# Reordering splits, residuals and low parts in a one-layer vision tower

**Profiler page.** The page is one execution under the profiler, slowest core; times in us unless marked ns, Lnnn a source line. Parts: engine busy times, 40 slices in busy tenths (PEclk is TensorE's granted clock), DMA queues, the critical chain, the costliest instruction groups (busy, mean ns, idle before and its releaser), DMA issues.

```text
span 118.3 us, 2123 instructions
## 1 busy us (share of the span) xinstructions
PE 104.3 (88%) x705; PEld 94.7 (80%) x705; DVE 83.2 (70%) x248; ACT 59.0 (50%) x134; POOL 42.1 (36%) x49
## 2 busy tenths in 40 slices
PE   5999963999999899972983899999999999999970
PEld 2589843888988598752983799999999999999970
DVE  2037598539199969618999998798799566668860
ACT  2201818769855197115744275276463665555400
POOL 8200000725993667600739997890000000000000
PEclk9999999589999999998599557999999999999997
DMA  3999926995000000000000000000001000000002
GB/s 61 400 340 382 305 80 184 374 382 198 0 3 3 6 0 0 0 0 0 6 0 0 0 0 0 3 0 6 0 0 67 0 6 0 0 0 3 0 0 86
DMA packets 4256, 8.55 MB, mean 72 GB/s; under 512 B 513, under 2 KB 1926, under 8 KB 4246
## 3 DMA queue, kind: packets, MB, share of 16 engines
q1 hardware_dynamic: 3782, 7.56, 18.9%
q10 hardware_dynamic: 432, 0.79, 1.7%
q0 software_dynamic: 32, 0.08, 0.2%
HBM read 7.98 MB, written 0.44 MB: 71 GB/s over the span
## 4 chain that ended last, share of the span: by engine, by line
PE 61%; DVE 19%; DMA 8%; issue 4%; ACT 2%; SPq 2%; DVEq 0%
PE bank L867 27%; DMA win_s<-win 8%; PE bank L1079 7%; PE bank L964 5%; PE bank L1083 5%; DVE xn L594 2%; PE bank L935 2%; DVE x_s L736 2%; PE bank L1037 2%; DVE st L573 2%; SPq L291 2%; DVE gmhl L746 2%; PE bank L1082 2%; PE bank L1081 2%; PE bank L982 1%
## 5 line engine op out<-in xcount | busy, mean ns | idle before, releaser
L537 ACT ACTIVATE x_s<-bank,pk 128x256 f32<-128x256 f32 (+1 forms) x36 | 18.0, 499 | 19.9 <-PE bank L867 19.7
L746 DVE TENSOR_TENSOR gmhl<-x_s,gmhl 128x256 fp32r<-128x256 f32 (+1 forms) x54 | 23.8, 468 | 5.2 <-ACT gmhl L545 4.9
L867 PE MATMUL bank<-xth,w_h 128*128 128x256 f32 (+1 forms) x72 | 23.6, 329 | 0.0
L545 ACT ACTIVATE gmhl<-x_s 128x256 fp32r<-128x256 f32 (+1 forms) x36 | 15.6, 437 | 12.3 <-DVE x_s L736 12.3
L1079 PE MATMUL bank<-w_hl,gmhl 128*128 128x384 f32 x56 | 19.5, 379 | 2.4 <-POOL w_hl L340 2.4
L867 PE MATMUL bank<-xtl,w_h 128*128 128x256 f32 (+1 forms) x72 | 21.1, 306 | 0.0
L1083 PE MATMUL bank<-w_hl,gmhl 128*128 128x192 f32 (+1 forms) x75 | 20.1, 268 | 0.0
L736 DVE TENSOR_TENSOR x_s<-bank,x_s 128x256 f32<-128x256 f32 (+1 forms) x36 | 16.2, 452 | 2.5 <-PE bank L1037 2.5
L867 PEld LDWEIGHTS bank<-xth,w_h 128*128 128x128 f32 x72 | 14.6, 202 | 0.8 <-ACT x_s L537 0.4
L1083 PEld LDWEIGHTS bank<-w_hl,gmhl 128*128 128x128 f32 (+1 forms) x75 | 15.2, 202 | 0.0
L867 PEld LDWEIGHTS bank<-xtl,w_h 128*128 128x128 f32 x72 | 14.6, 202 | 0.0
(11 more groups left out here) (134 smaller groups left out, 225.4 us busy)
## 6 DMA issues: line engine op xcount, KB each, us to landing
stage<-w SPq DMA_DIRECT2D x6, 384.0 KB, 5.4
stage<-w SPq DMA_DIRECT2D x6, 288.0 KB, 7.0
x_s<-xt SPq DMA_DIRECT2D x3, 384.0 KB, 6.8
win_s<-win SPq DMA_DIRECT2D x1, 768.0 KB, 9.1
tokw_s<-tokw ACTq DMA_DIRECT2D x2, 288.0 KB, 4.1
x_s<-xt SPq DMA_DIRECT2D x3, 192.0 KB, 4.2
out<-h_s SPq DMA_DIRECT2D x4, 96.0 KB, 1.7
pkl<-late SPq DMA_DIRECT2D x1, 192.0 KB, 10.4
```

The costliest lines, as they stand in the source:

```text
L537: nc.scalar.activation(ge[:, i % GE_RING, :w], bank[6 + i % 2][:, :w], ACT.Gelu, bias=par_s[:, P_B1 + j:P_B1 + j + 1]).then_inc(gelu_done, 1)
L545: nc.scalar.activation(gmhl[:, i % RING, :w], gm[:, i % GE_RING, :w], ACT.Copy).then_inc(gmh_done, 1)
L746: last = v.tensor_tensor(gmhl[:, i % RING, dst], gm[:, i % GE_RING, src], gmhl[:, i % RING, src].bitcast(f32), ALU.subtract)
L867: last = mm(dst, a, b, start=start and k == 0, stop=stop and k == len(terms) - 1)
```

**Starting point.**

| | us |
|---|---|
| median of 3 runs | 119.36 (119.12 to 120.06) |
| the profiled execution | 120.45 |
| its span in the trace | 118.3 |
| TensorE (PE) busy | 104.3 (88%) |
| VectorE (DVE) busy | 83.2 (70%) |
| ScalarE (ACT) busy | 59.0 (50%) |
| GpSimd (POOL) busy | 42.1 (36%) |
| TensorE's share of the chain that ended last | 61% |

**Reference program.**

```python
h = tok(x, W, b)                                  # 16x16 patches, 768 -> 192, plus bias
n = layernorm(h)
x_proj, z, v1, v2 = split(n @ w_in + b_in, 4)     # 192 -> 768
filt = (sin(t * f / 64) @ w_filt + b_filt).T      # one filter per channel, length of the sequence
y = conv(x_proj, filt) * v1 * v2 * silu(z)
h = h + (y + conv3(n)) @ w_out + b_out
n = layernorm(h)
probs = softmax(n @ router_w + router_b)          # 8 experts, the two largest kept
h = h + sum_e gates[:, e] * (gelu(n @ w1[e] + b1[e]) @ w2[e] + b2[e])   # hidden width 288
```

**Patch.** On ScalarE, the second piece of w2 is rounded after gelu 1 instead of gelu 3, and the first piece of w1 is rounded after tile 2 of the first layernorm instead of ahead of it. On GpSimd, the first low part of w2 waits until the first chunk's gate values are ready, and the fourth low part of w1 and the second of w2 come ahead of the inverse deviations of tiles 2, 3 and 4. On VectorE, the splits of tiles 1 and 2 move in front of the embedding of tile 3 and the normalisation of tile 3, and the residuals of tiles 2 to 4 move from step 1 of the experts to in front of the copy of the first chunk's transposed gates. No operation is added or taken away, but for the one wait.

```diff
-W2_STEPS = {3: 1, 6: 2, 8: 3, 10: 4, 12: 5}
+W2_STEPS = {1: 1, 6: 2, 8: 3, 10: 4, 12: 5}
@@ GpSimd
             exponentials(0)
+            pool.wait_ge(ghl_ready, 3)
             low_w2(0)
+            low_w1(3)
+            low_w2(1)
             inverse_deviation(1, 2)
             inverse_deviation(1, 3)
-            low_w1(3)
             inverse_deviation(1, 4)
-            low_w2(1)
             low_w1(4)
@@ ScalarE
             deviation(3)
-            high_w1(0)
             cut_tile(0, 2, tr_done, 2)
             keep(2, 2)
+            high_w1(0)
             load_table(ACT.Silu)
@@ VectorE, first layernorm
             cut(0, 0)
+            cut(0, 1)
             embed(3)
+            cut(0, 2)
             normalise(0, 3, h_s)
-            cut(0, 1)
             embed(4)
-            cut(0, 2)
             normalise(0, 4, h_s)
@@ VectorE, experts
             gate_values(0)
+            residual(2)
+            residual(3)
+            residual(4)
             gates_down(0)
...
-                if i == 1:
-                    residual(2)
-                    residual(3)
-                    residual(4)
```

**Estimate beforehand.** The prediction took TensorE, waiting on other engines and then running slowly, to bound the kernel where the change acts. It summed 2.4 + 0.9 - 1.0 = 2.3 us, plus 1.5, to 3.8 us less: 115.5 us, range 113.3 to 117.6.

**After the run.** New time over old: 0.960, so faster.

The changed kernel takes 115.15 us (median; 114.21 to 115.41), the kernel before, timed beside it, 119.71 us (119.12 to 120.33): a ratio of 0.960, 95% interval 0.953 to 0.968. Of the kernel before, 44 more executions were timed later, in two groups with medians of 119.29 and 119.14 us; against these 115.15 us is 4.0 to 4.1 us less, and not 4.6. The profiled execution took 115.29 us with a span of 113.1 us, 5.2 us less than the 118.3 us of before.

What follows compares the result with a forecast made beforehand.

Steps and rivals of the forecast that it cites:

- TensorE's 2.4 us wait for the second w2 piece goes: Between 61.8 and 64.1 us TensorE waits for w2's second low part, made late by GpSimd; making it earlier saves 2.4 us.
- Half speed costs 3 us in 6: After its gaps TensorE's clock is about 0.5; some 6 us of this costs about 3 us, half counted as gain, 1.5 us.
- A wait of about 1 us reappears at the third w2 piece: TensorE would wait about 1 us for the third w2 piece, still behind two w1 pieces; subtracted as 1.0 us.
- VectorE keeps being held up: While GpSimd works, VectorE stays held up, as in its 3.02 us subtraction; a drawback given no size in the sum.
- The residuals give 0.9 us: Residuals (0.88 us) run before the gates' copy, where VectorE idles, so the first down products start about 0.9 us sooner.
- The splits at the start give nothing: First projection moves up almost 2 us, but the next transpose waits for the normalised fourth tile: 0.2 us either way.
- The sum: Wait, residuals and new wait make 2.3 us; with 1.5 us for half speed, 3.8 us less in all.
- The strongest case for no gain: GpSimd-stretched VectorE low parts become the limit, third w2 wait equals the second's, clock falls: 119.2 us; within 1% given 0.08.

**Why the prediction was right in its number and wrong in its main step.**

The forecast was 115.5 us, and 115.15 us was measured. **The main cause of the gain is that GpSimd's subtractions no longer hold up VectorE, which sets the time while the experts start.** This is about the stretch from VectorE's copy of the first chunk's gates to its first work on the second chunk's router products. With GpSimd's new order alone (and the rounding on ScalarE that it needs) it fell from 22.30 to 18.27 us, 4.03 of the 4.78 us that the whole change takes from it, and the kernel's median fell from 119.29 to 116.32 us. With everything but this order the median was 118.24 us. The stretches are from one trace of each kernel, and the whole times gained up to 1.3 us less than they say.

- *TensorE's 2.4 us wait for the second w2 piece goes, and the time falls by 2.4 us.* The wait went, but it wasn't what set the time. In the kernel before, with 2.12 us of products of zeros in that wait, TensorE was never slow afterwards, and the stretch took 1.11 us less. With only the w2 piece made early, the wait was gone and the stretch 2.29 us shorter, where this step and the next would have given 3.9 us. With only the w1 piece made early it fell by 2.62 us, although the w2 piece kept its place. The wait went there too: 1.5 us of it came from VectorE's delay, and the rest was hidden by a TensorE that was itself at half speed for longer.
- *Half speed costs 3 us in 6, of which half comes back, 1.5 us.* The granted clock of 0.50 was real, but VectorE was busy without a gap at the same time (6.00 of 6.00 us). A slow TensorE cost what VectorE waited for it: 1.10 us before the second router values. The Trainium skill, "TensorE: Matmul & The Clock Gate", section "What's actually happening", has the 1.2 GHz level as the clock of an idle array. The trace of the kernel before agrees, as the clock fell behind its waits of 2.3 and 2.4 us; but with GpSimd's order alone changed it stayed at 1.00 behind a wait of 2.3 us. In either case a lower clock costs time only where TensorE is what others wait for.
- *A wait of about 1 us reappears at the third w2 piece.* It did: 0.75 us. It should not have been subtracted, since VectorE was the limit there too: it was busy 12.89 of the 13 us from 56 to 69 us.
- *VectorE keeps being held up.* This is the step that failed. It stood in the prediction as a drawback that stays, without a price. The hold-ups of its low parts and normalisations in the stretch in fact fell by 2.80 us (12.74 to 9.94 us for the same thirteen instructions), the largest term of all. The rows to price it were there: 1.15 us for a low part and 1.03 us for a normalisation beside a w1 piece that was to move, against 0.42 and 0.34 us without one, and 3.02 us for the one beside the w2 piece. Making the w1 piece early, and nothing else, took 1.42 us out of VectorE's stream.
- *The residuals give 0.9 us.* Right in size: with everything but GpSimd's order changed the stretch was 0.79 us shorter. They gave it because 0.88 us of work left VectorE's full stream for a gap of 2.17 us. TensorE did start its down products 0.84 us sooner after the gates' copy, but it wasn't the limit.
- *The splits at the start give nothing, 0.2 us either way.* The mechanism is as said: the first projection came about 2 us sooner, and 1.9 us of waiting for the normalised fourth tile followed. With the splits alone the medians were 119.18 us and, for the kernel before, 119.14 us; the ratio, 0.992 (0.986 to 0.998), leaves a small gain open, which no trace shows.
- *The sum.* It was 2.4 + 0.9 - 1.0 + 1.5 = 3.8 us. What the traces show is 2.80 (hold-ups) + 0.88 (residuals) + 1.10 (router products) = 4.78 us in that stretch, and 4.56 us between the medians (4.0 to 4.1 us against the later timings of the kernel before). The number was near because terms of the wrong engine happened to be as large.
- *The strongest case for no gain, VectorE as the limit, at 119.2 us.* Its premise was true, its conclusion was not: VectorE was the limit already, so that taking the conversions away from beside it was the gain. Its other two conditions did not come: the wait at the third piece was 0.75 us, not 2.4 us, and the granted clock was 1.00 from 60 to 78 us.

That two instructions of one kind take 0.42 and 1.15 us is shown to come from GpSimd by moving its work; by which path it does so is not measured here.

**What to carry to other kernels.**

When one engine waits and another has no gap, price the change on the one without a gap: here TensorE's 2.4 us wait and its half speed stood out in the lists of waits and clocks, and VectorE, busy for 15.86 of 16 us, set the time. Busy time isn't work: compare the length of the same instruction with and without a neighbour, and put GpSimd's subtractions where VectorE waits or reads from PSUM. Test each part by whole times as well as in a trace: here single traces gave up to twice the gain of the medians. Before a wait is counted as a gain, follow it back to what made its releaser late.

**What the runs showed of the hardware that was not expected.**

- A hold-up can outlast more than one of GpSimd's instructions. The 3.02 us low part began at 62.19 us and ended at 65.21 us, behind three of them in a row (an inverse root, a w2 piece and the first part of a w1 piece, 62.06 to 64.94 us), and came out the same in four other kernels that kept this order (3.00 to 3.04 us).
- The instant of the gates' copy moved by 2.13 us (50.57 to 52.70 us) in traces of kernels whose work before it hardly differs. The four with the copy at 50.57 to 50.79 us show a granted clock of 1.00 from 21 to 25 us, the four with it at 51.94 to 52.70 us one of 0.57 to 0.72 there. So a difference of up to 2 us in the start of two traces is not to be put down to the change.
- A wait of TensorE of the same length was followed by half speed in one trace and not in another. Behind the wait of 2.3 us at the first down products the granted clock was 0.50 in the kernel before (from 55.6 to 58.6 us) and 1.00 with GpSimd's order alone changed and with the wait filled.
